# Two conditioned FFN layers: layer 0's sequences mixed first, its 256-point transform split into a butterfly and two 128-point products

### What does this kernel compute?

```python
def condition(r, k, v, w, u, time_emb):        # k and v are the same input here
    tf = sigmoid(sum(time_emb, -1))
    decay = exp(-exp(w)) * (0.5 + 0.5 * tf)
    ek = exp(min(k, 30)); ekv = ek * v
    nf, df = forward scans over T:  a = a * decay + ekv,  b = b * decay + ek
    nb, db = the same scans, reversed in time
    euk = exp(min(u + k, 30))
    return sigmoid(r) * (nf + nb - ekv + euk * v) / max(df + db - ek + euk, 1e-8) * (0.8 + 0.2 * tf)

def ffn0(h):                                   # wq: ternary weights, scale = mean |w|
    def hlin(x, w): return act_quant(fwht(x)) @ weight_quant(w).T
    return hlin(silu(hlin(h, w_gate)) * hlin(h, w_up), w_down)

def ffn1(h):
    def lin(x, w): return act_quant(x) @ weight_quant(w).T
    return lin(rms_norm(silu(lin(h, w_gate)) * lin(h, w_up), ln_weight), w_down)

x = x + ffn0(condition(x, f, f, w0, u0, cond))
x = x + ffn1(condition(x, f, f, w1, u1, cond))
```

### What was edited?

The units are ordered so that layer 0's sequences 0, 1 and 2 come first. Layer 0's mix is written in place into `nd`; a butterfly (sum and difference of the two channel chunks) writes it to `tx_pl`, and TensorE multiplies each half by the 128-point matrix. The butterfly of sequence 0 is on VectorE, the other three on GpSimd. The reciprocal goes to PSUM for all units but one, and the mix reads it there; the mix of sequences 1 and 2 of layer 0 moves to VectorE. The sum over the time embedding becomes a product with ones on TensorE and a short reduction, and the sigmoid becomes a tanh. The loads are reordered, only the 128-point constants are loaded, and the orders of all engines and of the PSUM banks are new. With that the cast of the identity goes from VectorE to ScalarE, the rounding of weights 2 and 3 from VectorE to GpSimd, and VectorE keeps three of its six `round_normed`; GpSimd has five `quantise_in1` for two and six `quantise_normed` for five.

```diff
 def unit(l, b):
-    return 2 * b + l
+    return UNITS.index((l, b))
+UNITS = ((0, 0), (0, 1), (0, 2), (1, 0), (0, 3), (1, 1), (1, 2), (1, 3))
+MIXED_BY_POOL = (4,)
...
-        cond_sb = sb("cond_sb", [P, B, TD])
+        cond_sb = sb("cond_sb", [TD // TDF, B, TDF])
-        const_sb = sb("const_sb", [P, CK * C + 2 * P])
+        const_sb = sb("const_sb", [P, 3 * P])
...
+        inv_ps = rate_ps[:, 64:64 + T].rearrange("p (a t) -> p a t", a=1)
...
+        def inverse_home(u):
+            return dprod[u % 2][:] if u in MIXED_BY_POOL else inv_ps
...
@@ sync
             load_plane(k_pl, fT, 0, k_in)
-            load_plane(tx_pl, xT, 0, xt_in)
-            load_weight(0)
-            load_weight(1)
-            sp.dma_start(const_sb[:], consts).then_inc(const_in, 16)
-            load_plane(k_pl, fT, 1, k_in)
+            load_weight(0)
+            load_plane(k_pl, fT, 1, k_in)
+            load_weight(1)
+            sp.dma_start(const_sb[:, 2 * P:3 * P], consts[:, 0:P]).then_inc(const_in, 16)
+            sp.dma_start(const_sb[:, 0:2 * P], consts[:, CK * C:CK * C + 2 * P]).then_inc(const_in, 16)
+            load_plane(tx_pl, xT, 0, xt_in)
@@ gpsimd (and the like on vector)
             def mix0(b):
...
-                TT(of_batch(cond_pl[0], b), num_of(unit(0, b)), inverse_of(unit(0, b)), ALU.mult).then_inc(cond_set[0], 1)
+                TT(num_of(u), num_of(u), inverse_of(u), ALU.mult).then_inc(mix_set, 1)
+            def butterfly(b):
+                u = unit(0, b)
+                pool.wait_ge(mix_set, u + 1)
+                for k, op in enumerate((ALU.add, ALU.subtract)):
+                    TT(of_batch(tx_pl, b)[:, k], num_of(u)[:, 0], num_of(u)[:, 1], op).then_inc(cond0_set, 1)
@@ scalar
-                AT(cexp[:], csum[:], ACT.Exp, scale=-1.0).then_inc(cexp_set, 1)
+                AT(ctanh[:], csum[:], ACT.Tanh, scale=0.5).then_inc(ctanh_set, 1)
+            def identity16():
+                act.wait_ge(const_in, 32)
+                AT(ident16[:], ident, ACT.Copy).then_inc(ident16_set, 1)
@@ tensor
+            def cond_parts():
+                pe.wait_ge(cst_set, 6)
+                pe.wait_ge(cond_in, 16)
+                MM(claim("cs", 0)[:, 0:B * TDF], ones[0:TD // TDF, :], cond_sb[:].rearrange("p b f -> p (b f)"), start=True, stop=True
+                   ).then_inc(parts_ready, 1)
             def hadamard_in(t):
...
-                product(claim("f0", t)[:, 0:C], lambda g: tok(cond_pl[0], g, t), lambda g: had256[:, g, :], CK, f0_ready)
+                for g in range(CK):
+                    last = MM(dst[:, g * P:(g + 1) * P], tok(tx_pl, g, t), had128, start=True, stop=True)
@@ vector
+                if u >= 1:
+                    dve.wait_ge(mix_set, u)
-                RECIP(dprod[u % 2][:, 0], dprod[u % 2][:, 0]).then_inc(inv_set, 1)
+                RECIP(inverse_home(u)[:, 0], dprod[u % 2][:, 0]).then_inc(inv_set, 1)
@@ vector, head of its order
             set_constants()
             cond_sum()
+            clip_own(0, 0)
+            own_v(0, 0)
+            time_factor()
+            amplitudes()
+            decays()
             clip_ek(0)
-            time_factor()
-            decays()
-            clip_own(0, 0)
+            clip_own(1, 0)
             scan_gains()
-            clip_own(1, 0)
-            forward(0, 0, 0, NUM)
-            own_v(0, 0)
             forward(0, 0, 0, DEN)
             forward(0, 0, 1, DEN)
-            forward(1, 0, 0, NUM)
+            forward(0, 0, 0, NUM)
+            forward(0, 0, 1, NUM)
             weight_scale(0)
-            forward(1, 0, 0, DEN)
-            identity16()
...
```

More of the change, by code:

```diff
@@ L447, in _ @@
             times_v(0)
-            scale_x(0)
-            own_v(1, 0)
-            cut(0, 0, 0)
-            weight_round(0)
-            weight_round(1)
[L453 to L469, removed]
+            cut(0, 0, 0)
+            cut(0, 0, 1)
+            weight_round(0)
+            times_v(1)
+            floor_den(0, 0)
+            times_v(2)
+            scale_x(0)
+            den_product(0, 0)
+            cross(0, 0)
+            own_v(0, 1)
+            times_v(3)
+            own_v(0, 2)
+            weight_round(1)
+            scale_x(1)
             add_den(0, 1)
@@ L472, in _ @@
             floor_den(0, 1)
-            scale_x(1)
+            dequant_in0(0)
+            den_product(0, 1)
             cross(0, 1)
-            den_product(0, 1)
+            dequant_in0(1)
+            weight_round(2)
             with_x(1)
-            scale_x(2)
+            weight_round(4)
+            butterfly(1)
+            add_den(0, 2)
+            add_num(0, 2)
+            floor_den(0, 2)
+            weight_round(5)
+            den_product(0, 2)
+            add_den(1, 0)
+            scale_x(2)
@@ new lines, in _ @@
+            floor_den(1, 0)
+            dequant_in0(2)
+            cross(0, 2)
+            dequant_in0(3)
+            with_x(2)
+            den_product(1, 0)
+            weight_round(3)
+            butterfly(2)
+            own_v(1, 0)
+            dequant_rotated(0)
+            add_den(0, 3)
+            add_num(1, 0)
+            scale_x(3)
+            cross(1, 0)
+            own_v(0, 3)
+            floor_den(0, 3)
+            own_v(1, 1)
+            den_product(0, 3)
+            dequant_rotated(1)
@@ L478, in _ @@
+            add_num(0, 3)
+            dequant_in0(4)
+            cross(0, 3)
             add_den(1, 1)
-            mix0(1)
-            scale_x(3)
+            with_x(3)
+            quantise_in1(0)
+            dequant_in0(5)
             floor_den(1, 1)
             add_num(1, 1)
+            mix0(3)
             den_product(1, 1)
[L484 to L487, removed]
-            cross(1, 1)
-            floor_den(0, 2)
@@ L490, in _ @@
[L490 to L497, removed]
+            butterfly(3)
+            own_v(1, 2)
+            cut(1, 2, 0)
+            dequant_rotated(2)
+            dequant_in1(0)
+            own_v(1, 3)
+            dequant_in1(1)
+            cut(1, 2, 1)
+            cross(1, 1)
+            times_ln(0, 0)
+            dequant_in0(6)
@@ L498, in _ @@
+            times_ln(0, 1)
+            inverse_rms(0)
             add_den(1, 2)
-            dequant_in1(0)
+            add_num(1, 2)
+            cut(1, 3, 1)
+            quantise_normed(0)
             floor_den(1, 2)
[L501 to L506, removed]
+            dequant_rotated(3)
             den_product(1, 2)
+            dequant_normed(0)
             cross(1, 2)
-            dequant_rotated(2)
@@ L524, in _ @@
-            add_num(0, 3)
-            cross(0, 3)
-            inverse_rms(1)
-            with_x(3)
-            dequant_normed(1)
[L529 to L540, removed]
+            dequant_in1(2)
+            inverse_rms(1)
@@ L541, in _ @@
+            dequant_in1(3)
+            dequant_in0(7)
+            den_product(1, 3)
+            cross(1, 3)
+            quantise_normed(1)
+            dequant_normed(1)
+            dequant_rotated(5)
             times_ln(2, 0)
-            times_ln(2, 1)
             inverse_rms(2)
             dequant_normed(2)
-            quantise_normed(2)
             dequant_in1(4)
-            dequant_rotated(5)
-            times_ln(3, 1)
+            quantise_in1(4)
+            dequant_in1(5)
+            quantise_in1(5)
@@ L740, in _ @@
             table_exp()
+            exp_w()
+            exp_uk(0, 0)
             exp_k(0)
-            exp_w()
-            exp_cond()
-            tanh_x(0)
-            exp_uk(0, 0)
+            tanh_cond()
             exp_uk(1, 0)
             weight_sum(0)
+            exp_k(1)
+            exp_uk(1, 1)
+            exp_uk(0, 1)
             weight_sum(1)
-            cut(1, 0, 0)
-            cut(0, 0, 1)
-            exp_uk(1, 1)
-            exp_k(1)
-            exp_uk(0, 1)
-            weight_sum(2)
-            weight_sign(0)
-            weight_sign(1)
-            weight_sum(3)
-            weight_sum(4)
-            table_silu()
-            tanh_x(1)
-            cut(0, 1, 0)
-            weight_sum(5)
-            quantise_in0(0)
-            cut(0, 1, 1)
-            round_in0(0)
-            quantise_in0(1)
-            weight_sign(2)
+            table_silu()
+            weight_sign(0)
+            tanh_x(0)
+            cut(0, 1, 0)
+            weight_sum(2)
+            weight_sum(3)
+            cut(0, 2, 0)
+            cut(0, 1, 1)
+            weight_sum(4)
+            tanh_x(1)
+            cut(0, 2, 1)
+            identity16()
+            quantise_in0(0)
+            weight_sign(1)
+            quantise_in0(1)
+            weight_sum(5)
             silu0(0, 0)
@@ L807, in _ @@
+            tanh_x1(0)
             copy_hB(2, 0)
             copy_hT(3, 0)
-            weight_sign(5)
-            tanh_x1(1)
-            copy_hB(2, 1)
-            copy_hT(3, 1)
+            round_in0(4)
+            copy_hT(3, 1)
+            cut(1, 1, 0)
+            round_rotated(1)
```

(319 more changed lines are left out.)

630 lines of the change are left out of this document (192 added, 438 removed), and 24 rows, old and new, of the table BANKS.

### What does the profiler show before the change?

How to read it: one execution, slowest core, us unless ns; L and a number is a source line. 1 busy time by engine, 2 the same in 40 slices (tenths; PEclk the granted TensorE clock), 3 DMA queues, 4 the chain that set the end, 5 groups by cost and what they waited for, 6 DMA issues and landing times.

```text
span 163.9 us, 3020 instructions
## 1 busy us (share of the span) xinstructions
PE 115.2 (70%) x850; PEld 89.2 (54%) x860; DVE 146.4 (89%) x306; ACT 129.3 (79%) x193; POOL 109.7 (67%) x138
## 2 busy tenths in 40 slices
PE   0002016508879867999989999899999999778073
PEld 0002015304469763679865799668779968544062
DVE  0299999999999999999999999999999879989942
ACT  3396999999998699988889998598787486849530
POOL 0068472999999999987997997985333319544500
PEclk9999999999999999999999999999999999999759
DMA  2999999500000000000000000000000000010001
GB/s 52 354 416 407 409 406 333 186 0 0 2 0 6 0 0 0 0 6 0 0 0 4 0 2 4 32 0 34 6 0 0 4 32 0 32 38 2 32 0 64
DMA packets 7041, 11.73 MB, mean 72 GB/s; under 512 B 497, under 2 KB 5233, under 8 KB 7025
## 3 DMA queue, kind: packets, MB, share of 16 engines
q1 hardware_dynamic: 6736, 11.40, 18.6%
q10 hardware_dynamic: 288, 0.14, 0.5%
HBM read 10.49 MB, written 1.05 MB: 70 GB/s over the span
## 4 chain that ended last, share of the span: by engine, by line
DVE 44%; PE 33%; issue 11%; ACT 4%; DMA 4%; POOL 1%; DVEq 1%; ACTq 0%
PE bank L940 16%; PE had_pair L945 9%; PE bank L935 9%; DVE nd L1319 7%; DVE nd L1311 7%; DVE dprod L1349 5%; DMA k_pl<-fT_dram 4%; DVE xk_pl L1373 3%; DVE sH L1505 3%; DVE sF L1432 2%; DVE h L1405 2%; DVE h_both L1485 2%; POOL hw_both L431 1%; DVE s L1386 1%; DVE xk_pl L1295 1%
## 5 line engine op out<-in xcount | busy, mean ns | idle before, releaser
L931 PE MATMUL bank<-wsum,ones 128*128 128x1 f32 x12 | 3.3, 348 | 29.1 <-ACT wg L616 12.2
L431 POOL TENSOR_TENSOR hw_both<-h_both,lnw_sb 128x512 f32<-128x512 f32 x12 | 16.1, 1344 | 9.8 <-DVE h_both L1485 9.8
L1319 DVE TENSOR_TENSOR_SCAN nd<-rate_ps,nd 128x256 f32<-128x256 f32 x32 | 20.2, 667 | 0.0
L931 PEld LDWEIGHTS bank<-wsum,ones 128*128 128x128 f32 x12 | 3.0, 312 | 29.9 <-issue 29.9
L945 PE MATMUL had_pair<-const_sb,hC 128*128 128x128 f32 x128 | 17.2, 278 | 0.4 <-ACT qF L677 0.4
L945 PE MATMUL had_pair<-const_sb,hT 128*128 128x128 f32 x128 | 17.1, 276 | 0.0
L945 PEld LDWEIGHTS had_pair<-const_sb,hC 128*128 128x128 f32 x128 | 15.8, 192 | 1.2 <-issue 0.9
L945 PEld LDWEIGHTS had_pair<-const_sb,hT 128*128 128x128 f32 x128 | 15.8, 192 | 0.7 <-issue 0.4
L1349 DVE RECIPROCAL dprod<-dprod 128x256 f32<-128x256 f32 x8 | 13.9, 1738 | 0.0
L1485 DVE SCALAR_TENSOR_TENSOR h_both<-bank,s,sg 128x512 f32<-128x512 f32 x16 | 11.8, 744 | 1.7 <-PE bank L940 1.3
L320 POOL TENSOR_TENSOR own<-xk_pl,k_pl 128x512 f32<-128x512 f32 x7 | 9.6, 1367 | 4.5 <-DVE xk_pl L1295 2.9
(11 more groups left out here) (133 smaller groups left out, 394.8 us busy)
## 6 DMA issues: line engine op xcount, KB each, us to landing
stage<-w0g_dram SPq DMA_DIRECT2D x1, 1024.0 KB, 8.3
stage<-w0u_dram SPq DMA_DIRECT2D x1, 1024.0 KB, 10.3
stage<-w0d_dram SPq DMA_DIRECT2D x1, 1024.0 KB, 14.8
hw_both<-w1g_dram SPq DMA_DIRECT2D x1, 1024.0 KB, 16.7
h_both<-w1u_dram SPq DMA_DIRECT2D x1, 1024.0 KB, 15.4
x_pl<-x_dram SPq DMA_DIRECT2D x1, 1024.0 KB, 12.9
stage<-w1d_dram SPq DMA_DIRECT2D x1, 1024.0 KB, 5.8
out_dram<-x_pl SPq DMA_DIRECT2D x8, 128.0 KB, 1.7
```

What stands on the lines that cost most here:

```text
L431: TT(hw[t % 2][:, cols(j)], h1[t % 2][:, cols(j)], lnw_sb[:, cols(j)], ALU.mult).then_inc(hw_set[j], 1)
L1319: nc.vector.tensor_tensor_scan(rows, decay[:, l, kk, b:b + 1].to_broadcast([P, T]), rows, 0.0, ALU.mult, ALU.add).then_inc(back_set[m], 1)
```

### What were the times without the change?

| | |
|---|---|
| time, median of 3 runs | 166.09 us (165.57 to 171.89) |
| profiled execution: time / span | 165.7 us / 163.9 us |
| busy: VectorE (DVE) | 146.4 us, 89% |
| busy: ScalarE (ACT) | 129.3 us, 79% |
| busy: TensorE (PE) | 115.2 us, 70% |
| busy: GpSimd (POOL) | 109.7 us, 67% |
| chain that ended last | DVE 44%, PE 33%, issue 11%, ACT 4%, DMA 4%, POOL 1% |
| first part of k lands | 6.9 us |
| first scan starts on VectorE | 10.5 us |

### What was expected?

The prediction took VectorE to set the pace until about 120 us, then TensorE, then a dependent tail. VectorE sheds 6.5 us, TensorE 5.5; counting 5.5 to 6 gives 160.3 us, between 155 and 166.

### Faster or slower?

Run time went down by 3.7%.

The changed kernel takes 160.31 us (median of 4 runs, 158.56 to 160.98) against 165.92 us before. The ratio is 0.963, with a 95% interval of 0.953 to 0.974: faster, by 5.6 us between the medians. The ratio is taken over fast runs alone, without one slow run of each kernel (171.89 us before, 160.98 us after), so it is a little lower than the ratio of the medians, 0.966. The profiled execution took 160.66 us, with a span of 158.8 us for 163.9 us before.

A forecast was written before the change was run, and what follows sets the result against it.

The forecast's parts named there:

- VectorE bounds the kernel, and its work was taken as the sum: From the head to about 120 us VectorE sets the pace; it sheds 4 + 1.5 + 1 = 6.5 us.
- small head work: Some small operations in the head leave VectorE, about 1 us, counted within its 4 us.
- VectorE 4 us lighter without the mixes: VectorE loses cast, two weight roundings, three quantised copies and head work, gains about 3.5 us: about 4 us lighter.
- The layer 1 mix gets cheaper with its factor in PSUM: VectorE's layer 1 mix, 1.37 us against layer 0's 0.68, gets part back with the inverse in PSUM: perhaps 1.5 over four.
- The cast was priced at 1.58 us: The identity cast leaves VectorE, taking 1.58 us of its work away.
- TensorE's 5.5 us from the split transform: The transform of 256 on TensorE goes from 9.8 us to about 4.3, at 0.134 us per 128-column pass.
- Layer 0 first fills TensorE's starved stretch: TensorE, busy 3.21 of 10 us from 30 to 40 us, gets work that now waits until after 60 us.
- An earlier start by 1 us: The head's first scan, at 10.5 us, should start about 1 us earlier.
- The tail of dependent steps stays about as long: The dependent steps at the kernel's end keep about their length, so 5.5 to 6 us is counted.
- GpSimd as the danger: GpSimd's extra 8 us limits the mixing and delays layer 1's last sequences: about 170 us; slower by over 2%: 0.09.

### Why was the prediction right, and which of its terms were not?

The main cause of the gain: VectorE, full from 10 us to about 120 us in both kernels (busy 108.2 of 109.5 us before and 108.2 of 110.2 after), has 6.0 us less to do (146.4 us busy before, 140.4 after), and the time fell from 165.92 to 160.31 us, by 5.6. In the profiles the span fell by 5.1 us: the first scan came 0.7 us earlier, and the rest took 4.4 us less, with 5.2 us less work on VectorE in it. With three of the edits that lighten VectorE put into the kernel before, in its own orders, VectorE lost 4.1 us and the kernel took 162.14 us, 3.9 less than before. With the new orders, but with the reciprocals in SBUF, the whole transform, the cast and two roundings on VectorE and the long sum put back, it took 167.15 us, more than before.

- **VectorE bounds the kernel, and its work was taken as the sum.** Right. The forecast had it shed 6.5 us with the earlier start; the traces show 5.9, of which 5.2 is work after the first scan and 0.7 the earlier start. The forecast counted about 1 us of small head work and the earlier start of 1 us both, and the first is largely contained in the second: ahead of the first scan VectorE is busy 2.7 us for 3.4. Putting the cast and two weight roundings back gave it 3.4 us of operations and cost 3.2 us (163.55 us in all).
- **VectorE 4 us lighter without the mixes.** Near: 6.0 less the 2.6 of the mixes is 3.4. Part of the gap is a collision that the new order brought: one sum of two planes, which took 0.69 us before, starts just behind a GpSimd product and takes 1.73.

```profile
19.87 1.26 POOL L314 TENSOR_TENSOR ekv_pl<-ek_pl,k_pl 128x512 f32<-128x512 f32 x1
19.95 1.73 DVE L1364 TENSOR_TENSOR nd<-nd,own 128x512 f32<-128x512 f32 x1
```

- **The layer 1 mix gets cheaper with its factor in PSUM.** Right in kind, too small in size: 1.5 us over four mixes were expected, and 5.5 us became 2.9, so 2.6. The slow mixes of the kernel before overlapped GpSimd operations. The timeline of before has, on the two engines:

```profile
67.32 1.28 POOL L369 TENSOR_TENSOR nd<-nd 128x512 f32<-128x512 f32 x1
67.34 1.80 DVE L1373 SCALAR_TENSOR_TENSOR xk_pl<-nd,amp,dprod 128x512 f32<-128x512 f32 x1
...
68.55 1.17 POOL L361 TENSOR_TENSOR dprod<-nd 128x256 f32<-128x256 f32 x1
```

  The mix begins 0.02 us behind a GpSimd operation, takes 1.80 us where an unhindered one takes 0.74, and ends 0.5 us after it. GpSimd's next product, 0.73 us by itself, then takes 1.17. With the reciprocals back in SBUF and all else as after, seven mixes took 7.7 us for 4.9, and the kernel 161.81 us. The Trainium skill, SBUF — State Buffer, "Who interferes with whom", says that a VectorE instruction with two SBUF inputs contends with a GpSimd instruction that reads SBUF, and that one with at most one such input does not, outside the modes in which VectorE uses two ports; these rows agree, with 0.73 us for every layer 1 mix once one input lay in PSUM. PSUM is not faster in itself: the quickest layer 1 mix of the kernel before, from SBUF, took 0.74 us too, and with the new orders alone all four took 0.73 to 0.79 us from SBUF. What counts is which engine starts first: with the new orders alone the first of these mixes starts 0.16 us ahead of a GpSimd sum, and the sum is the one that is stretched, to 1.70 us, where seven such sums in the changed kernel took 1.28 each:

```profile
73.84 0.73 DVE L1408 SCALAR_TENSOR_TENSOR xk_pl<-nd,amp,dprod 128x512 f32<-128x512 f32 x1
74.00 1.70 POOL L348 TENSOR_TENSOR nd<-nd,own 128x512 f32<-128x512 f32 x1 [1.26 <-DVE nd L1352]
```

- **The cast was priced at 1.58 us.** Right as time on VectorE, too high as work. Put back at another place it took 0.66 us. Both times it ended under 0.1 us behind a running GpSimd operation, so even the 0.66 may hold a wait; ScalarE did the cast in 0.30. The cast has only one input, so what the rows show here is the overlap, and not that a second input was the reason.
- **TensorE's 5.5 us from the split transform.** This step failed twice over. The product fell by 3.8 us, from 9.8 to 6.0, and not to 4.3. The forecast priced every pass at the 0.134 us of long series. A series of eight took that, 1.06 us, and four series of four took 0.61 to 0.68 us, but the first two tiles took 1.2 us each, double the price, and that alone is 1.3 of the missing 1.7 us:

```profile
31.01 1.19 PE L988 MATMUL bank<-const_sb,tx_pl 128*128 128x128 f32 x4 [3.43 <-issue]
32.28 1.20 PE L988 MATMUL bank<-const_sb,tx_pl 128*128 128x128 f32 x4
46.30 1.06 PE L988 MATMUL bank<-const_sb,tx_pl 128*128 128x128 f32 x8
```

  Before, too, the first eight passes of the transform took 3.75 us and the next eight 1.89. The granted clock reads 1.00 in all these stretches, and why the first ones are slow was not tested. And the split as a whole was worth nothing: with the transform whole and no butterfly the kernel took 159.94 us, at the same ratio of 0.963 to the kernel before. A busy time of 19.2 in 20 us did not make TensorE a limit worth seeing beside VectorE, which was busy 19.7.
- **Layer 0 first fills TensorE's starved stretch.** It did, 7.0 us for 3.2 between 30 and 40 us, but the new orders as a whole are behind no measured gain: from the first scan on, the kernel with them alone took 153.1 us and the kernel before 153.4.
- **An earlier start by 1 us.** The profiled run shows 0.7, and that is partly chance: in two kernels with the same loads the first scan came at 8.68 and at 7.25 us, 1.8 and 3.3 us earlier than before. How much the head matters was not in the forecast: with the long sum of the time embedding and its load ahead of the small vectors, the first scan came 1.96 us later and the end of the span 1.9 us later (162.98 us in all). What delayed it was the small load, which landed after 6.9 us for 2.9, and not the sum, which was done sooner.
- **The tail of dependent steps stays about as long.** Right: the last add of layer 1 came 16.5 us behind the last add of layer 0 before, and 17.2 us after.
- **GpSimd as the danger.** The forecast gave it 8 us more; it got 4.4 (109.7 to 114.1), partly because the products of 256 took 0.73 us each in place of the 0.86 that collisions had made of them. It was 19.6 us busy of 20 from 40 to 60 us and 19.07 from 80 to 100, and up to 120 us the timeline shows no wait of VectorE for it. Later VectorE waited once, 1.45 us, for a GpSimd product, and TensorE once, 1.06 us, for a quantising on GpSimd; what these two waits cost was not measured:

```profile
130.85 1.22 DVE L1551 TENSOR_REDUCE sH<-hw_both 128x1 f32<-128x1024 f32 x1 [1.45 <-POOL hw_both L447]
```

So the time of 160.3 us came from the right engine, with one term too small, the mixes, and the term of TensorE too large in size and without effect. The forecast took 5.5 to 6 us out of 6.5 and 5.5 without working out how the two add, and what it took is close to VectorE's part alone. That forecast and median agree to 0.1 us is luck, as single runs of the changed kernel lie 2.4 us apart. What stays open is the share of single orders, of the units against those of the engines: they were changed together and only as a whole were they seen to bring nothing.

### What carries over to other kernels?

Where one engine is full for most of the span, add up when it starts and how long it is busy from there, and price every part of a change by what it does to these two; here these two and an idle time of 10.5 to 12.3 us make the span of all eight kernels, while the split that took work from an engine only nearly as full, and gave some to the full one, brought nothing. Look at the durations of one form of instruction: where they spread (0.74 to 1.82 us for one mix), look for an operation of the other engine beside the long ones; the excess can be a wait counted as busy. For the mixes with two inputs in SBUF, moving one to PSUM took it away. An order that brings new overlaps can bring such waits back, as with the sum of 1.73 us here. Put the smallest load that the first operation needs ahead of larger ones in its queue.

### What did the runs show of the hardware?

- A VectorE mix with two inputs in SBUF, and a cast, that started behind a running GpSimd instruction were recorded as busy until that one had ended: a mix of 0.68 us took 2.28 beside a rounding of 1.97 and ended 0.5 us behind it, and a cast took 1.58, 0.66 and 0.64 us in three kernels and ended 0.07 to 0.09 us behind the GpSimd operation each time. Where the mix started first, the GpSimd sum beside it took 1.70 us for 1.28.
- A load of 4 KB took 2.3 to 3.0 us from issue to landing ahead of the other load of its queue, and 5.9 to 6.9 us behind one of 128 KB. A load of 1 KB took 2.9, 4.3 and 5.4 us in three kernels with the same loads, and the first scan came at 7.25, 8.68 and 9.78 us with it.
- Passes of a 128-column float32 product took 0.13 us each in a series of eight and 0.15 to 0.17 in series of four, but 0.30 in the first two tiles at 31 us, before which TensorE had been busy for 1.1 of 11 us. The granted clock reads 1.00 throughout.
